# Second attention: one projection spread over three slots of a step

## The edit

The projection's twelve matmuls, which stood together in slot 2, are issued in three slots of the same step: the three of k = 0 in slot 1, the three of k = 1 in slot 2, the six of k = 2 and 3 in slot 3. The bank is taken ahead of the first, and completion is signalled by the last. The programs of the other engines are as before.

```diff
--- before.py
+++ after.py
@@ -1027,14 +1027,17 @@
                     last = pe.transpose(bank[:, q * P:(q + 1) * P], osb[:, q * P:(q + 1) * P], ident[:, :])
                 last.then_inc(wide_ready, 1)
 
-            def project(c, which):
+            def project(c, which, ks):
                 i, part = c // 4, slice(c % 4 * P, (c % 4 + 1) * P)
-                for t in (2, 3):
-                    pe.wait_ge(*read(("x", TB * i + t)))
-                w = (wq, wk)[which]
-                bank = take(("qk"[which], c))
-                prod3(pe, bank[:, :], lambda k: (w[0][:, k, part], w[1][:, k, part]),
-                      lambda k: (x_hi[:, k, :], x_lo[:, k, :]), range(KT)).then_inc(wide_ready, 1)
+                w, key = (wq, wk)[which], ("qk"[which], c)
+                if ks[0] == 0:
+                    for t in (2, 3):
+                        pe.wait_ge(*read(("x", TB * i + t)))
+                    take(key)
+                last = prod3(pe, bank_of(key)[:, :], lambda k: (w[0][:, k, part], w[1][:, k, part]),
+                             lambda k: (x_hi[:, k, :], x_lo[:, k, :]), ks, ks[0] == 0, ks[-1] == KT - 1)
+                if ks[-1] == KT - 1:
+                    last.then_inc(wide_ready, 1)
 
             def turn_x(n):
                 pe.wait_ge(xn_ready, n + 1)
@@ -1075,8 +1078,8 @@
                         turn_out(u - 3)
                     if q == 2 and p % 2 == 0 and 0 <= u - 3 < UNITS:
                         weigh(u - 3)
-                    if q == 2 and p % 4 < 2 and 0 <= c < CHUNKS:
-                        project(c, p % 4)
+                    if q > 0 and p % 4 < 2 and 0 <= c < CHUNKS:
+                        project(c, p % 4, {1: (0,), 2: (1,), 3: (2, 3)}[q])
                     if q < 3 and 0 <= old < PAIRS:
                         turned_scores(old, q)
                 for i in range(B):
```

## What the kernel has to compute

```python
def _L1_attn_ref(x, wq, wk, wv, wo):       # x: the layer norm of the stream
    q, k, v = (proj(wq), proj(wk), proj(wv))      # 32 heads of 16
    q = _apply_rope(q, sin, cos)
    k = _apply_rope(k, sin, cos)
    scores = jnp.einsum('bnth,bnsh->bnts', q, k) * (1.0 / math.sqrt(h))
    scores = jnp.where(causal, scores, -jnp.inf)
    attn = jax.nn.softmax(scores, axis=-1)
    out = jnp.einsum('bnts,bnsh->bnth', attn, v)
    ...
    return jnp.einsum('btc,dc->btd', out, wo)
```

## The kernel as it stood

| what | before |
|---|---|
| time, median of three (range) | 3037.45 us (3032.27 to 3040.49) |
| the profiled execution: its time, its span | 3030.01 us, 3028.1 us |
| TensorE matmuls busy | 2053.0 us, 68% |
| VectorE busy | 1758.7 us, 58% |
| ScalarE busy | 1320.5 us, 44% |
| GpSimd busy | 1104.9 us, 36% |
| mean granted TensorE clock | 0.683 |

### Profiler output for the unedited kernel

The page is one execution under the profiler, slowest core; times in us unless marked ns, Lnnn a source line. Parts: engine busy times, 40 slices in busy tenths (PEclk is TensorE's granted clock), DMA queues, the critical chain, the costliest instruction groups (busy, mean ns, idle before and its releaser), DMA issues. The chain is left out here.

```text
span 3028.1 us, 35902 instructions
## 1 busy us (share of the span) xinstructions
PE 2053.0 (68%) x9194; PEld 1208.9 (40%) x9194; DVE 1758.7 (58%) x6288; ACT 1320.5 (44%) x3567; POOL 1104.9 (36%) x1198
## 2 busy tenths in 40 slices
PE   3747752677777777626676648376488988888847
PEld 2526631333333333313333326254254545444335
DVE  4354447877878787987777333544455454554243
ACT  1121118778777777727777211112033333333311
POOL 0002212777757676726666600000233233233100
PEclk9957755555556555656656669577677968778768
DMA  2021121111111111101111100101221221122011
GB/s 75 0 98 58 53 65 38 34 34 34 40 41 44 37 40 41 43 9 37 44 36 29 61 25 0 22 0 58 68 72 59 61 72 61 54 72 62 5 26 52
DMA packets 106094, 132.98 MB, mean 44 GB/s; under 512 B 45480, under 2 KB 45608, under 8 KB 104976
## 3 DMA queue, kind: packets, MB, share of 16 engines
q1 hardware_dynamic: 105872, 130.61, 14.4%
HBM read 90.28 MB, written 40.24 MB: 43 GB/s over the span
## 5 line engine op out<-in xcount | busy, mean ns | idle before, releaser
L1960 ACT ACTIVATE at0l_sgn<-at0l_rest,at0l_state 128x256 bf16<-128x256 f32 (+2 forms) x648 | 390.2, 607 | 29.9 <-DVE at0l_state L2114 15.5
L1874 PE MATMUL at0l_turned<-at0l_q_stack,at0l_k_stack 50*128 50x512 f32 (+3 forms) x512 | 282.1, 551 | 141.8 <-DVEq L2291 73.6
L1219 DVE CUSTOM_DVE_ANT_0 at1l_s<-at1l_s,at1l_causal 128x128 f32<-128x128 f32 (+3 forms) x512 | 241.3, 516 | 165.2 <-PE at1l_s L981 159.9
L1855 PE MATMUL at0l_s<-at0l_k_new,at0l_q_new 48*128 48x128 f32 (+3 forms) x512 | 218.5, 601 | 166.6 <-DVE at0l_top L2069 147.7
L1960 ACT ACTIVATE at0l_sgn<-x,at0l_state 128x256 bf16<-128x256 f32 (+2 forms) x504 | 303.6, 606 | 40.7 <-DMA at0l_state<-at_guess_far 25.5
L1113 ACT ACTIVATE at1l_prob<-at1l_turned 128x512 f32<-128x512 f32 (+1 forms) x384 | 180.8, 523 | 256.4 <-PE at1l_turned L995 255.6
L1974 ACT ACTIVATE at0l_prob<-at0l_turned 128x512 f32<-128x512 f32 (+1 forms) x384 | 183.3, 514 | 227.5 <-PE at0l_turned L1881 224.7
L2022 POOL TENSOR_TENSOR at0l_below<-at0l_rest,at0l_above 128x256 f32<-128x256 f32 (+2 forms) x216 | 195.1, 913 | 231.4 <-DVE at0l_above L2146 231.2
L2034 POOL TENSOR_SCALAR at0l_drop<-at0l_rest,at0l_thr 128x256 bf16<-128x256 f32 (+2 forms) x216 | 265.1, 1243 | 29.8 <-DVE at0l_thr L2173 29.8
L2152 DVE MAX8 at0l_next<-at0l_below 128x8 f32<-128x256 f32 (+2 forms) x384 | 211.2, 554 | 24.4 <-POOL at0l_below L2022 24.4
L2022 POOL TENSOR_TENSOR at0l_below<-x,at0l_above 128x256 f32<-128x256 f32 (+1 forms) x168 | 151.4, 912 | 201.5 <-DVE at0l_above L2146 201.3
(11 more groups left out here) (596 smaller groups left out, 4638.6 us busy)
## 6 DMA issues: line engine op xcount, KB each, us to landing
at1l_qk_far<-at1l_roped SPq DMA_DIRECT2D x32, 512.0 KB, 3.0
at0l_q_new<-at_qk_far SPq DMA_DIRECT2D x192, 64.0 KB, 2.2
at0l_q_stack<-at_qk_far SPq DMA_DIRECT2D x192, 64.0 KB
at1l_q_stack<-at1l_qk_far SPq DMA_DIRECT2D x192, 64.0 KB, 2.3
at1l_k_stack<-at1l_qk_far SPq DMA_DIRECT2D x192, 64.0 KB, 2.2
at_qk_far<-at0p_roped SPq DMA_DIRECT2D x20, 512.0 KB, 2.8
at0l_k_new<-at_qk_far SPq DMA_DIRECT2D x192, 32.0 KB, 1.8
at0l_k_stack<-at_qk_far SPq DMA_DIRECT2D x192, 32.0 KB
```

Source lines behind the costliest of these rows:

```text
L1219: dve.tensor_tensor_reduce(s[k % 3][:, 0:w], s[k % 3][:, 0:w], causal[:, S - w:S], 1.0, 3 * NEG, ALU.add, ALU.max, top[:, p // 2 % 2, j, q ...
L1855: last = pe.matmul(s[b][:, 0:w], q_new[row:row + STACKED, 2 * (u % 2) + pair % 2, t * P:w], k_new[row:row + STACKED, u % 2, 0:w], start=Tr ...
L1874: pe.matmul(bank[:, at:at + (TB - key) * P], k_st[row:row + ROWS, u % 2, key * P:(key + 1) * P], q_st[row:row + ROWS, 2 * (u % 2) + pair % ...
L1960: act.activation(sgn[:, n % 3, 0:w], kept_scores(g, h, t), ACT.Sign, scale=-1.0, bias=state[g % 2][:, MID, col:col + 1], accum_out=signs[: ...
```

## A guess before measuring

It took TensorE, waiting for VectorE's row maxima, to pace the second attention's loop. Thirty projections losing 0.5 us each, 15 us, with little set against them, gave 3052 us, range 3024 to 3072.

## On the chip

The kernel now needs 0.52% more time.

| what | before | after |
|---|---|---|
| time, median of 13 runs each (range) | 3036.81 us (3024.75 to 3041.05) | 3052.02 us (3043.17 to 3062.89) |
| ratio to before, 95% interval | | 1.0052 [1.0041, 1.0063] |
| the profiled execution: its time, its span | 3030.01 us, 3028.1 us | 3045.8 us, 3043.9 us |
| mean granted TensorE clock | 0.683 | 0.688 |

The account below looks back on a forecast made before the run.

Parts of the forecast that it names:

- The direction and the place of the loss: Slower, chance 0.54, from lost cover at the end of projection steps in the second attention's loop.
- 2.37 us pass from the end of the projection to the restart: At the step's end in the second attention, only one score matmul would remain to cover the same 2.37 us.
- 0.5 us lost at each of the 30 projections that run beside scores, 15 us: Second attention: displaced useful work no longer covers TensorE's wait, 0.5 us per projection, 15 us; somewhat more at low clock.
- TensorE was idle for row maxima and for little else: Second attention's loop before the change: TensorE sets the pace, idle 66.6 us for VectorE's row maxima in 57 waits.
- The work is the same: TensorE in the second attention: still twelve matmuls for each of 32 projections; only their place in the step moves.
- its way to the other side: Second attention: spacing keeps the clock up for a quarter of 30 projections, gaining some 22 us; chance of faster 0.22.
- The waits for exponentials hardly show: Second attention: matmuls in slots 1 and 2 could hide waits for ScalarE's exponentials, but these are little; no size given.
- The rope and its transfer start later by the same: After each projection beside scores, the rope and its transfer start later by the same 0.5 us.

## Afterwards

### Why the prediction was right

The kernel was forecast at 3052 us, between 3024 and 3072, slower by 15 us; it measured 3052.02 us, 15.2 slower, with a ratio of 1.0052 [1.0041, 1.0063]. The direction and the place of the loss held. The sum of 15 us was composed of idle time alone, and in the trace idle time is only about half of the loss.

The main cause: the last matmuls of the projection now stand behind the scores of the last of the step's four slots. VectorE takes the rope (the rotation of queries and keys), which needs the whole projection, ahead of the row maximum of those scores, and this maximum frees the bank that TensorE needs for the next step's second score matmul. So TensorE has only one score matmul left to do, and waits 2.11 us in place of 1.77. With the last six matmuls moved from slot 3 to slot 2, and the split otherwise kept, the kernel took 3029.9 us in place of 3052.0; with three in slot 3 it took 3051.7, as with six; and with six in slot 3 but the row maximum taken ahead of the rope it took 3028.2. So it is not the splitting, but that a part of the projection stands there while VectorE keeps its order. The amount is not without effect: with all twelve in slot 3 it took 3071.8 us, and why it was 20 us more than with six is open.

What the place costs is in large part not the wait but the clock. Of the 17.7 us by which the loop of the second attention grew, 9.7 are idle time and 8.0 the same matmuls taking longer; with three matmuls in slot 3, and the same loss in all, it was 6.1 and 17.3, so the shares are those of one execution each. Where the cause was removed, most of what came back was matmul time: with the six matmuls moved to slot 2 it was 21.1 us less and the idle time the same, with the row maximum first 16.0 less and the idle time 4.7 less.

Point by point:

- 2.37 us pass from the end of the projection to the restart (the next step's second score matmul), and the change leaves nothing but one score matmul to cover them: held. The restart comes 2.76 us after the start of the last projection matmul both before and after; the idle part grew from 1.77 to 2.11 us.
- 0.5 us lost at each of the 30 projections that run beside scores, 15 us: this step missed in both factors. The usual wait grew by 0.34 us, and it stands behind 22 projections, since the other eight are followed by the projection of the values and do not wait. That makes 7.5 us. All waits for row maxima in the loop together did grow by 15.5 us (78.6 to 94.1), but not in this way, and waits for loads shrank by 6.5 us meanwhile (11.0 to 4.5), so that 9.7 us of idle time remain (102.7 to 112.4 us), not 15.
- TensorE was idle for row maxima and for little else: held in the loop, where they were 78.6 of 102.7 us.
- The work is the same: in matmuls yes (2903 in the loop), in time no. They took 8.0 us more (557.8 to 565.8). The prediction had the clock as its way to the other side, as a gain; it came as the second half of the loss. In the eleven chunks (128 columns of queries and keys) whose two projections end in such a wait, the time between their two ropes had been 10.5 to 10.7 us in ten, with the clock changing level within it. After the change it was 9.3 us at the full clock in four and 12.5 to 12.7 us at a mean of 0.59 to 0.60 in five. When the idle of 2.11 us was cut to 0.95 by matmuls that do nothing useful, no dependency being shortened, seven of the eleven were the short one, and the kernel took 3039.3 us, 4.1 above the kernel before of its session in place of 15.2. So it is shown that idle time at this place costs clock. That the growth from 1.77 to 2.11 us lowered it is not shown: with nine matmuls in slot 2 and three in slot 1 the usual wait was 1.77 us, as before the change, and the matmul time 13.1 us less than before. How the chip comes to either level in a given chunk is open.
- The waits for exponentials hardly show: held, 4.5 us before and 5.1 after in the same stretch.
- The rope and its transfer start later by the same: on average by more. Counted from the step's first score matmul, in these eleven chunks the first rope starts 10.80 us in place of 10.04, the second 11.26 in place of 10.14. Where the clock stayed up it was the opposite: the second rope started at 9.4 us, earlier than before, though it had waited 2.6 us for the store of the first, and this wait stopped the gain of the faster clock at 9.3 us between ropes.

The agreement of the total within 1 us is therefore partly luck: one term too large, one left out, of nearly the same size.

The order in VectorE's program cannot be judged apart from the place of the projection. Taking the row maximum first made the split kernel 24 us faster (3052.0 to 3028.2) and the kernel before 23 us slower (3036.8 to 3059.6): with the whole projection in slot 2 the scores of slot 3 come behind it, and VectorE sits idle for 5.95 us before it can start anything. Not tried was a second rope buffer, which would take away the wait for the store.

### What to carry to other kernels

When work is spread over slots to even out an engine, ask of its last piece what the other engine waits for, and in what order that engine then does things: the last piece belongs ahead of the work that covers the restart, or the consumer's order must move with it. Price such a move as idle time and, separately, as matmul time: here matmul time was about half of the loss in one profiled execution, and about three quarters in that of a variant with the same total. And before a faster stretch is counted as a gain, look for the next single buffer behind it.

### What the runs showed of the hardware

- Idle gaps of TensorE of about 2 us can cost more than their length. Filling 22 of them with 110 useless matmuls (the wait fell from 2.11 to 0.95 us) made the old work about 13.7 us shorter and cut the loss against the kernel before from 15.2 to 4.1 us. The page "TensorE: Matmul & The Clock Gate" of the Trainium skill says in Part 1 that "the default state is throttled, and activity releases the throttle"; this run agrees.
- The order of the work alone moves its matmul time. Over the runs the same 2903 matmuls of this loop took from 544.7 to 585.4 us, a difference of 1.3% of the kernel, and the same 33 matmuls took 6.78 us at a granted clock of 1.00 and 10.42 at 0.59.
- After the change, the time between a chunk's two ropes is nearly all or nothing in the clock: nine of eleven are 9.3 us or 12.5 to 12.7 us, side by side in one execution. With three matmuls in slot 3 and the same wait of 2.11 us it is 9.3 us in one, 11.4 in three and 12.4 to 12.6 in seven.
- The mean granted clock of a stretch says little of how fast its work ran: in this loop it was 0.78 before and 0.79 after, while the matmul time grew by 8.0 us. It also counts the waits.
- Total idle time is a poor measure of an order: the change and the variant with nothing in slot 3 had the same 112.4 us of it in the loop and differed by 21.1 us.
